# Layer 1 of a two-layer image kernel: ScalarE copies the query of 52 of 64 pairs, and VectorE multiplies the copy from SBUF

## The chip, the cores and the metric

The kernel runs on one core of one Trainium2 chip. The metric is the device time in microseconds (us) of one execution; lower is better. The engines are written as the profile writes them: PE is TensorE, PEld its weight loads, DVE is VectorE, ACT is ScalarE, POOL is GpSimd and SP is SyncE.

## What is computed

Four images of 128 channels and 128 x 128 pixels pass through two layers, each on a group-normed input and with a residual. Layer 0 is a block of layer norms, SiLU, a squared ReLU and a gate. The change touches layer 1 alone, which the reference states so (`xf` is the normed image as 128 channels by pixels, IC is 64):

```python
q = jnp.einsum('jc,bct->bjt', Wq, xf)
k = jnp.einsum('jc,bct->bjt', Wk, xf)
v = jnp.einsum('jc,bct->bjt', Wv, xf)
ek = jnp.exp(k)
eB = jnp.exp(B)
num = jnp.einsum('ji,bit->bjt', eB, ek * v)
den = jnp.einsum('ji,bit->bjt', eB, ek)
out = q * (num / den)
out = jnp.einsum('oj,bjt->bot', Wm, out)
```

## The kernel before

Every engine runs its own written program, and semaphores tie them; nothing is scheduled by a tool. An image is 32 tiles of 512 pixels. Layer 0 is a software pipeline over the tiles (`step(g)` on each engine). Layer 1 has only 64 rows of q, k and v, so it takes two tiles at once, a **pair**: one tile in partitions 0 to 63 of a bank, the other in 64 to 127. An image is 16 pairs. Layer 1 runs in three **bursts** of `layer_1(b, images, g)`: image 0 (16 pairs), image 1 (16 pairs), and images 2 and 3 together (32 pairs, at the end of the program). While a burst runs, layer 0 stands still except for a few pieces at both ends.

For each pair p of a burst:

- PE projects k, v and q of the pair into PSUM banks (the helpers `project`, line 557 where it is by halves, in `pair_round`). q has one bank, `q_bank` (bank 2). The query of pair p-3 is projected in round p, in two halves, the second at the end of the round (`qb_done`). `free_query` says when `q_bank` may be written again.
- ACT turns k into `e` (L852) and v into `vv` (L854), and later copies both outputs of Wm from PSUM to `ys0` and `ys1` (L834).
- POOL multiplies `ev` = e * v (L1015), and adds the two halves of the output into the image (`add_half`, L961).
- PE mixes e into the denominator and ev into the numerator (one numerator bank, two denominator banks). The numerator of the next pair waits for `ratio_ready`, since the bank must be free.
- DVE takes the reciprocal `rec` of the denominator (L1233, 64 times) and makes `ratio` = rec * numerator (L1239).
- `o` = (q + bias) * ratio. This is done in one of two ways. **On DVE** (`output`, L1223): one scalar_tensor_tensor that reads q from PSUM and the ratio from SBUF. **On POOL** (L1025): in this kernel POOL works on SBUF alone, so ACT first copies q with its bias to the single SBUF buffer `q_copy` (L858), and POOL multiplies copy and ratio.
- PE multiplies o by Wm (`last_half`).

DVE's order in the loop is rec of pair p-1, o of pair p-2, ratio of pair p-1. ACT's order in iteration p is: second output copy of pair p-5, e and v of pair p, `q_copy` of pair p-3 if there is one, first output copy of pair p-4. POOL's is: second addition of pair p-5, ev of pair p, o of pair p-3 if it is POOL's, first addition of pair p-4. Each engine works strictly in that order.

Which pairs are POOL's is set by

```python
def on_pool(p, pairs):
    return p % 5 in (1, 3) and 3 <= p < pairs - 4
```

That is pairs 3, 6, 8 and 11 of a burst of 16, and 3, 6, 8, 11, 13, 16, 18, 21, 23 and 26 of the burst of 32: 18 POOL pairs and 46 DVE pairs (a "P pair" and a "D pair" below). In steady flow five pairs make a period: D, D, P, D, P.

Of the kernel before, what the change touches and what calls it, by code (L numbers as in the profile page):

```python
# [42 lines left out]
ALU = mybir.AluOpType  # L43
# [12 lines left out]
PAIRS = TILES // 2  # L56
# [19 lines left out]
def preact_kernel(nc, x, consts, vecs, rows, w_whiten, w_key_t, w_recep_t, w_value_t, w_out_t,  # L76
                  w_qkv_t, b_t, w_m_t, out):
    with ExitStack() as ctx:
        def sb(name, cols, dtype=F32):
            return ctx.enter_context(nc.sbuf_tensor(name, [C, cols], dtype))  # L80

        def sbs(names, cols):
            return [sb(n, cols) for n in names.split()]

        def sems(names):
            return [ctx.enter_context(nc.semaphore(n)) for n in names.split()]
# [17 lines left out]
        bias_qkv = sbs("bias_qkv0 bias_qkv1", 3)  # L104
# [36 lines left out]
        ev, o, q_copy = sbs("ev0 ev1", TILE), sbs("o0 o1", TILE), sb("q_copy", TILE)  # L141
        rec, ratio = sbs("rec0 rec1", TILE), sbs("ratio0 ratio1", TILE)
# [28 lines left out]
        k_half, v_half, q_half, kb_done, vb_done, qb_done, den_done, num_done, ob_done = sems(  # L171
            "k_half v_half q_half kb_done vb_done qb_done den_done num_done ob_done")
        e_ready, v_ready, ev_ready, q_ready, rec_ready, ratio_ready, o_ready, ys_ready, y_ready, last_y_ready = sems(
            "e_ready v_ready ev_ready q_ready rec_ready ratio_ready o_ready ys_ready y_ready last_y_ready")
# [75 lines left out]
        def on_pool(p, pairs):  # L250

            return p % 5 in (1, 3) and 3 <= p < pairs - 4

        def copies_before(b, p, pairs):

            return b * sum(on_pool(i, PAIRS) for i in range(PAIRS)) + sum(on_pool(i, pairs) for i in range(p))

        def rounds_before(b):

# [81 lines left out]
        def _(pe):  # L341
# [159 lines left out]
            def layer_1(b, images, g):  # L501

                pairs = images * PAIRS
                more = b + images < IMAGES

                def need(sem_, count, each=1):
                    pair_wait(pe, sem_, b, count, each)
# [7 lines left out]

                def free_query(p):

                    if on_pool(p - 1, pairs):
                        pe.wait_ge(q_ready, copies_before(b, p, pairs))
                    else:  # L520
                        need(o_ready, p)
# [179 lines left out]
        def _(act):  # L701
# [122 lines left out]
            def layer_1(b, images, g):  # L824

                pairs = images * PAIRS

                def need(sem_, count, each=1):
                    pair_wait(act, sem_, b, count, each)

                def copy(p, h, dst, src):

                    need(ob_done, p * 2 + h + 1, 2)
                    f(dst, src, ACT.Copy).then_inc(ys_ready, 1)  # L834

                act.wait_ge(bias_ready, b + 1)
                def sum_copy(p, r):

                    need(y_ready, (p - 1) * 2 + r + 1, 2)
                    copy(p, r, ys[r][:, :], bank[r][:, :])  # L840

                for p in range(pairs + 1):
                    if pair_on(p, 5, pairs):
                        sum_copy(p - 5, 1)
                    if pair_on(p, 0, pairs):
                        if p == PAIRS:
                            act.wait_ge(bias_ready, b + 2)
                        bias = bias_qkv[p // PAIRS]
                        need(den_done, p - 1)
                        need(ev_ready, p - 1)  # L850
                        need(kb_done, p + 1)
                        f(e[p % 2][:, :], k_of(p)[:, :], ACT.Exp, bias=bias[:, 1:2]).then_inc(e_ready, 1)  # L852
                        need(vb_done, p + 1)
                        f(vv[p % 2][:, :], v_of(p)[:, :], ACT.Identity, bias=bias[:, 2:3]).then_inc(v_ready, 1)  # L854
                    if on_pool(p - 3, pairs):
                        need(qb_done, p - 2)
                        need(o_ready, p - 4)
                        f(q_copy[:, :], q_bank[:, :], ACT.Identity,  # L858
                          bias=bias_qkv[(p - 3) // PAIRS][:, 0:1]).then_inc(q_ready, 1)
                    if images == 1 and p == 0:  # L860
                        tanh(g - 4)
                    if images > 1 and p == 7:
                        scale_weights(b + 1)
                    if pair_on(p, 4, pairs):
                        sum_copy(p - 4, 0)
                    if images == 1 and p == 10:
                        input_affine(g)
                    if images == 1 and p == 12:
                        norm(1, g - 1)
                    if images == 1 and p == 14:  # L870
                        norm(2, g - 2)
                sum_copy(pairs - 4, 1)
                for r in range(2):
                    sum_copy(pairs - 3, r)
                if images == 1:
                    f(warm[:, :], vec[:, 0:1], ACT.Silu)
                    relu(g - 3, 0)
                    for h in range(2):
                        need(y_ready, (pairs - 3) * 2 + h + 1, 2)
                        copy(pairs - 2, h, ys[h][:, :], (bank[7], bank[2])[h][:, :])  # L880
                    silu(g - 1)
                    for h in range(2):
                        copy(pairs - 1, h, e[h][:, :], (bank[4], bank[7])[h][:, :])
                    scaled(g)
                else:
                    need(ob_done, (pairs - 1) * 2, 2)
                    f(e[0][:, :], bank[2][:, :], ACT.Copy).then_inc(ys_ready, 1)
# [156 lines left out]
        def _(dve):  # L1044
            v = nc.vector
# [162 lines left out]
            def layer_1(b, images, g):  # L1208

                pairs = images * PAIRS  # L1210

                def need(sem_, count, each=1):
                    pair_wait(dve, sem_, b, count, each)

                def output(p):

                    q, to = v_bank if p == pairs else q_bank, o[(p - 1) % 2]
                    need(ob_done, (p - 2) * 2, 2)
                    if on_pool(p - 2, pairs):
                        need(o_ready, p - 1)  # L1220
                    need(qb_done, p)
                    need(ratio_ready, p)
                    v.scalar_tensor_tensor(out=to[:, :], in0=q[:, :], scalar=bias_qkv[(p - 1) // PAIRS][:, 0:1],  # L1223
                                           in1=ratio[p % 2][:, :], op0=ALU.add, op1=ALU.mult).then_inc(o_ready, 1)

                if images == 1:
                    moments(1, g - 1)
                    third_stats(g - 2)
                    moments(2, g - 2)
                for p in range(1, pairs + 1):  # L1230
                    need(den_done, p)
                    need(ratio_ready, p - 2)
                    v.reciprocal(rec[p % 2][:, :], den_bank[(p - 1) % 2][:, :]).then_inc(rec_ready, 1)  # L1233
                    if p > 1 and not on_pool(p - 2, pairs):
                        output(p - 1)
                    need(num_done, p)
                    need(rec_ready, p)
                    need(o_ready, p - 2)
                    v.tensor_tensor(ratio[p % 2][:, :], rec[p % 2][:, :], num_bank[:, :], ALU.mult).then_inc(ratio_ready, 1)  # L1239
                    if images > 1 and p == 2:  # L1240
                        stats_taken(b + 1, 1)
                        group_norm(b + 1, 1, 0)
                    if images > 1 and p == 4:
                        group_norm(b + 1, 1, 1, bank[0])
                    if images > 1 and p == 6:
                        group_norm(b + 1, 1, 2)
                    if images > 1 and p == 7:
                        dve.wait_ge(bias_done, b + 2)
                        v.tensor_copy(bias_qkv[1][:, :], bank[0][:, 0:3]).then_inc(bias_ready, 1)
                output(pairs)  # L1250
                if images > 1:
                    for count, tile, y in ((pairs * 2 - 3, pairs * 2 - 4, bank[7]),
                                           (pairs * 2 - 1, pairs * 2 - 1, bank[4]),
                                           (pairs * 2, pairs * 2 - 2, bank[3])):
                        need(ob_done, count, 2)
                        at = tile_at(b * TILES + tile)
                        v.tensor_tensor(at, at, y[:, :], ALU.add).then_inc(last_y_ready, 1)
# [48 lines left out]
```

## Time and profile before

| What | Value |
| --- | --- |
| median of 3 runs | 1594.65 us (1594.58 to 1595.11) |
| the profiled execution's own time | 1594.5 us |
| its span, first to last instruction | 1592.5 us |
| granted TensorE clock, mean | 0.996 |
| busy: PE, DVE, POOL, ACT | 1541.5, 1409.8, 1380.8, 1345.6 us |
| layer-1 bursts, by the first and last DVE reciprocals | 405.4 to 475.5, 789.1 to 859.1, and 1440.1 to 1584.2 us |

The profiled execution took 1594.5 us, of which the span covers 1592.5; the rest lies around it. A busy PE is the union of its matmuls, whose ends are modelled, so the distance between the starts of its matmuls says more than the share. Idle time in brackets at the end of a timeline row is that of the engine just before the instruction, with the releaser of the wait.

### The profile page before, as it was taken

How to read it: one execution, taken by the hardware profiler on the slowest of the kernel's cores; microseconds unless marked ns; L12 is line 12 of the kernel's file. 1: busy time of each engine (PE TensorE's matmuls, PEld its weight loads, DVE VectorE, ACT ScalarE, POOL GpSimd, SP SyncE). 2: the span in 40 equal slices, each digit the busy share in tenths (PEclk: the TensorE clock that was granted, in tenths of full speed). 3: DMA queues.
4: the chain of work that ended last, by engine and by line, in shares of the span. 5: the costliest groups of instructions: out<-in, count | busy, mean ns of one | idle time of the engine just before them, and what ended most of it. 6: DMA issues, size and time to landing. Idle time of an engine off the chain costs nothing.

```text
span 1592.5 us, 30582 instructions
## 1 busy us (share of the span) xinstructions
PE 1541.5 (97%) x8510; PEld 982.8 (62%) x8510; DVE 1409.8 (89%) x4695; ACT 1345.6 (84%) x2858; POOL 1380.8 (87%) x1638
## 2 busy tenths in 40 slices
PE   1899999999999999999999999999999999999998
PEld 1677777777436777777544677777767777763332
DVE  6689999988998999988899999998888888868998
ACT  2799999999668999999866999999999999975664
POOL 0699999999799999999888999999999999975997
PEclk9899999999999999999999999999999999999999
DMA  8300000000163000000036100000000000000323
GB/s 318 135 1 1 1 2 1 1 1 1 65 228 132 1 1 1 1 1 1 1 140 231 54 1 1 1 1 2 1 1 1 1 1 1 1 1 27 133 107 159
DMA packets 13221, 70.23 MB, mean 44 GB/s; under 512 B 1664, under 2 KB 3072, under 8 KB 6144
## 3 DMA queue, kind: packets, MB, share of 16 engines
q1 hardware_dynamic: 12048, 67.61, 11.3%
q8 instruction: 70, 1.15, 0.3%
q14 instruction: 95, 0.78, 0.2%
q10 hardware_dynamic: 1008, 0.70, 0.1%
HBM read 34.74 MB, written 33.55 MB: 43 GB/s over the span
## 4 chain that ended last, share of the span: by engine, by line
PE 86%; POOL 8%; DVE 2%; issue 2%; ACT 1%; DMA 1%; SPq 0%; POOLq 0%; DVEq 0%; ACTq 0%
PE bank L402 28%; PE bank L349 14%; PE bank L345 13%; PE bank L391 9%; PE bank L392 9%; PE bank L393 9%; PE bank L557 3%; POOL xs L961 3%; POOL ev L1015 3%; POOL o L1025 1%; DVE gn_in L1051 1%; DMA xs<-x 1%; DVE rec L1233 1%; DVE halves L1098 0%; SPq L277 0%
## 5 line engine op out<-in xcount | busy, mean ns | idle before, releaser
L912 POOL TENSOR_TENSOR kk<-kk 128x512 f32<-128x512 f32 x512 | 532.3, 1040 | 57.0 <-ACT kk L759 56.8
L402 PE MATMUL bank<-kk,value_t 128*128 128x512 f32 x1024 | 522.6, 593 | 0.0
L759 ACT ACTIVATE kk<-bank,bias_kr 128x512 f32<-128x512 f32 x512 | 336.3, 681 | 8.5 <-PE bank L393 6.4
L391 PE MATMUL bank<-z_hi,wkr_hi 128*128 128x512 f32 x640 | 325.8, 509 | 0.7 <-DVE z_lo L1130 0.5
L392 PE MATMUL bank<-z_hi,wkr_lo 128*128 128x512 f32 x640 | 253.0, 395 | 0.0
L393 PE MATMUL bank<-z_lo,wkr_hi 128*128 128x512 f32 x640 | 252.3, 394 | 0.0
L940 POOL TENSOR_TENSOR rstd<-moment,minus_half 128x8 f32<-128x8 f32 x124 | 203.0, 1637 | 21.9 <-DVE moment L1109 21.4
L1233 DVE RECIPROCAL rec<-bank 128x512 f32<-128x512 f32 x64 | 214.4, 3350 | 2.8 <-PE bank L345 2.8
L738 ACT ACTIVATE normed<-t,shift,rstd 128x128 f32<-128x128 f32 x512 | 211.7, 503 | 2.6 <-POOL shift L955 2.5
L1187 DVE SCALAR_TENSOR_TENSOR bank<-th,bank 128x512 f32<-128x512 f32 x128 | 89.1, 696 | 125.7 <-PE bank L402 125.7
L349 PEld LDWEIGHTS bank<-cst,normed 128*128 128x128 f32 x1024 | 127.7, 141 | 90.7 <-issue 68.2
L402 PEld LDWEIGHTS bank<-kk,value_t 128*128 128x128 f32 x1024 | 164.6, 190 | 17.4 <-issue 5.1
L349 PE MATMUL bank<-cst,normed 128*128 128x128 f32 x1024 | 155.0, 274 | 6.8 <-ACT normed L738 6.8
L961 POOL TENSOR_TENSOR xs<-xs,ys 128x512 f32<-128x512 f32 x120 | 150.6, 1277 | 1.4 <-ACT ys L834 1.4
L768 ACT ACTIVATE u<-bank,rstd 128x128 f32<-128x128 f32 x512 | 145.9, 368 | 6.8 <-DVE bank L1173 3.9
L391 PEld LDWEIGHTS bank<-z_hi,wkr_hi 128*128 128x128 f32 x640 | 121.8, 190 | 46.8 <-issue 30.6
L392 PEld LDWEIGHTS bank<-z_hi,wkr_lo 128*128 128x128 f32 x640 | 121.9, 190 | 42.2 <-issue 30.4
L1173 DVE SCALAR_TENSOR_TENSOR bank<-bank,moment,g_row 128x128 f32<-128x128 f32 x512 | 144.4, 350 | 0.1
L345 PEld LDWEIGHTS bank<-two_out_t,s 128*128 128x128 f32 x1024 | 135.0, 193 | 14.1 <-issue 2.5
L345 PE MATMUL bank<-two_out_t,s 128*128 128x128 f32 x1024 | 137.1, 277 | 1.9 <-ACT s L775 1.9
L393 PEld LDWEIGHTS bank<-z_lo,wkr_hi 128*128 128x128 f32 x640 | 120.6, 189 | 28.1
L1109 DVE BATCH_NORM_AGGREGATE moment<-halves 128x2 f32<-128x9 f32 x1536 | 135.4, 157 | 0.3
(105 smaller groups left out, 3341.8 us busy)
## 6 DMA issues: line engine op xcount, KB each, us to landing
out<-xs SPq DMA_DIRECT2D x30, 1024.0 KB, 3.9
xs<-x SPq DMA_DIRECT2D x24, 1024.0 KB, 4.8
xs<-x SPq DMA_DIRECT2D x15, 512.0 KB, 11.4
out<-xs SPq DMA_DIRECT2D x2, 512.0 KB, 2.6
out<-xs SPq DMA_DIRECT2D x4, 256.0 KB, 2.3
xs<-x SPq DMA_DIRECT2D x2, 256.0 KB, 9.2
key_t<-w_key_t ACTq DMA_DIRECT2D x1, 256.0 KB, 7.7
value_t<-w_value_t SPq DMA_DIRECT2D x1, 256.0 KB, 11.1
```

What stands on the lines that cost most here:

```text
L345: return mm(dst, lhs, rhs, start=True, stop=True)
L349: last = nc.tensor.transpose(dst[:, piece(i)], src[:, piece(i)], ident)
L391: mm(dst, wkr_hi[:, w], z_hi[:, :], start=True, stop=False)
L392: mm(dst, wkr_lo[:, w], z_hi[:, :], start=False, stop=False)
L393: return mm(dst, wkr_hi[:, w], z_lo[:, :], start=False, stop=True)
L402: mm(bank[5][:, :], value_t[:, piece(j)], kk[:, j * TILE:(j + 1) * TILE], start=(j == 0), stop=(j == HJ - 1)).then_inc(v_done, 1)
L738: last = f(normed[i][:, piece(q)], x[:, piece(q)], ACT.Identity, bias=shift[i][:, q:q + 1], scale=rstd[i][:, q:q + 1])
L759: f(kk[:, j * TILE:(j + 1) * TILE], bank[3 + j % 2][:, :], ACT.Relu, bias=bias_kr[:, j:j + 1]).then_inc(relu_ready, 1)
L912: tt(k, k, k, ALU.mult).then_inc(k_ready, 1)
L940: tt(rstd_20[:, :], moment_20[:, 1::2], minus_half[:, :], ALU.pow).then_inc(rstd_ready[0], 1)
L961: tt(y, y, source[:, :], ALU.add).then_inc(y_ready, 1)
L1233: v.reciprocal(rec[p % 2][:, :], den_bank[(p - 1) % 2][:, :]).then_inc(rec_ready, 1)
```

## The change

`copied(p, pairs)` is true for all pairs of a burst but the last four: 12, 12 and 28 pairs, 52 in all. For these ACT now makes `q_copy`, where it did so only for the 18 P pairs, so 34 copies are added. Who computes o stays as it was: `on_pool` is not touched. On the 34 D pairs that are copied, DVE's o becomes a tensor_tensor of `q_copy` and `ratio`, both in SBUF, and waits for `q_ready` in place of `qb_done`; PE may write `q_bank` again once the copy is done. The last four D pairs of each burst (12 in all) are as before. The copy of pair p-3 now waits for o of pair p-4, since there is one buffer.

```diff
--- before.py
+++ after.py
@@ -251,9 +251,13 @@
 
             return p % 5 in (1, 3) and 3 <= p < pairs - 4
 
+        def copied(p, pairs):
+
+            return 0 <= p < pairs - 4
+
         def copies_before(b, p, pairs):
 
-            return b * sum(on_pool(i, PAIRS) for i in range(PAIRS)) + sum(on_pool(i, pairs) for i in range(p))
+            return b * (PAIRS - 4) + min(p, pairs - 4)
 
         def rounds_before(b):
 
@@ -515,7 +519,7 @@
 
                 def free_query(p):
 
-                    if on_pool(p - 1, pairs):
+                    if copied(p - 1, pairs):
                         pe.wait_ge(q_ready, copies_before(b, p, pairs))
                     else:
                         need(o_ready, p)
@@ -852,9 +856,9 @@
                         f(e[p % 2][:, :], k_of(p)[:, :], ACT.Exp, bias=bias[:, 1:2]).then_inc(e_ready, 1)
                         need(vb_done, p + 1)
                         f(vv[p % 2][:, :], v_of(p)[:, :], ACT.Identity, bias=bias[:, 2:3]).then_inc(v_ready, 1)
-                    if on_pool(p - 3, pairs):
+                    if copied(p - 3, pairs):
                         need(qb_done, p - 2)
-                        need(o_ready, p - 4)
+                        need(o_ready, p - 3)
                         f(q_copy[:, :], q_bank[:, :], ACT.Identity,
                           bias=bias_qkv[(p - 3) // PAIRS][:, 0:1]).then_inc(q_ready, 1)
                     if images == 1 and p == 0:
@@ -1218,10 +1222,14 @@
                     need(ob_done, (p - 2) * 2, 2)
                     if on_pool(p - 2, pairs):
                         need(o_ready, p - 1)
-                    need(qb_done, p)
                     need(ratio_ready, p)
-                    v.scalar_tensor_tensor(out=to[:, :], in0=q[:, :], scalar=bias_qkv[(p - 1) // PAIRS][:, 0:1],
-                                           in1=ratio[p % 2][:, :], op0=ALU.add, op1=ALU.mult).then_inc(o_ready, 1)
+                    if copied(p - 1, pairs):
+                        dve.wait_ge(q_ready, copies_before(b, p, pairs))
+                        v.tensor_tensor(to[:, :], q_copy[:, :], ratio[p % 2][:, :], ALU.mult).then_inc(o_ready, 1)
+                    else:
+                        need(qb_done, p)
+                        v.scalar_tensor_tensor(out=to[:, :], in0=q[:, :], scalar=bias_qkv[(p - 1) // PAIRS][:, 0:1],
+                                               in1=ratio[p % 2][:, :], op0=ALU.add, op1=ALU.mult).then_inc(o_ready, 1)
 
                 if images == 1:
                     moments(1, g - 1)
```

Where the instructions stand. First ACT, at the start of image 0's burst, from e of pair 2 on; `e0`, `v0` and `ys0` are the even buffers. Before:

```order
L852 ACTIVATE e0<-bank3,bias_qkv0 128x512 [waits kb_done,ev_ready,den_done]
L854 ACTIVATE v0<-bank4,bias_qkv0 128x512 [waits vb_done]
L852 ACTIVATE e1<-bank3,bias_qkv0 128x512 [waits kb_done,ev_ready,den_done]
L854 ACTIVATE v1<-bank4,bias_qkv0 128x512 [waits vb_done]
L852 ACTIVATE e0<-bank3,bias_qkv0 128x512 [waits kb_done,ev_ready,den_done]
L854 ACTIVATE v0<-bank4,bias_qkv0 128x512 [waits vb_done]
L834 ACTIVATE ys0<-bank0 128x512 [waits ob_done]
L834 ACTIVATE ys1<-bank1 128x512 [waits ob_done]
L852 ACTIVATE e1<-bank3,bias_qkv0 128x512 [waits kb_done,ev_ready,den_done]
L854 ACTIVATE v1<-bank4,bias_qkv0 128x512 [waits vb_done]
L834 ACTIVATE ys0<-bank0 128x512 [waits ob_done,y_ready]
L834 ACTIVATE ys1<-bank1 128x512 [waits ob_done,y_ready]
```

and after the change, from the same instruction:

```order
L856 ACTIVATE e0<-bank3,bias_qkv0 128x512 [waits kb_done,ev_ready,den_done]
L858 ACTIVATE v0<-bank4,bias_qkv0 128x512 [waits vb_done]
L856 ACTIVATE e1<-bank3,bias_qkv0 128x512 [waits kb_done,ev_ready,den_done]
L858 ACTIVATE v1<-bank4,bias_qkv0 128x512 [waits vb_done]
L862 ACTIVATE q_copy<-bank2,bias_qkv0 128x512 [waits qb_done]
L856 ACTIVATE e0<-bank3,bias_qkv0 128x512 [waits kb_done,ev_ready,den_done]
L858 ACTIVATE v0<-bank4,bias_qkv0 128x512 [waits vb_done]
L862 ACTIVATE q_copy<-bank2,bias_qkv0 128x512 [waits o_ready,qb_done]
L838 ACTIVATE ys0<-bank0 128x512 [waits ob_done]
L838 ACTIVATE ys1<-bank1 128x512 [waits ob_done]
L856 ACTIVATE e1<-bank3,bias_qkv0 128x512 [waits kb_done,ev_ready,den_done]
```

The copy of pair 0 (the first `q_copy` row) stands behind v of pair 3, and from pair 1 on each copy stands between v of one pair and `ys0` of another.

Then DVE in the same burst, from the ratio of pair 3 to o of pair 5 (o of pair 3 is POOL's and so is missing here). Before:

```order
L1239 TENSOR_TENSOR ratio0<-rec0,bank6 128x512 [waits o_ready,rec_ready,num_done]
L1233 RECIPROCAL rec1<-bank5 128x512 [waits ratio_ready,den_done]
L1239 TENSOR_TENSOR ratio1<-rec1,bank6 128x512 [waits o_ready,rec_ready,num_done]
L1233 RECIPROCAL rec0<-bank7 128x512 [waits ratio_ready,den_done]
L1223 SCALAR_TENSOR_TENSOR o0<-bank2,bias_qkv0,ratio1 128x512 [waits qb_done,ratio_ready,o_ready,ob_done]
L1239 TENSOR_TENSOR ratio0<-rec0,bank6 128x512 [waits o_ready,rec_ready,num_done]
L1233 RECIPROCAL rec1<-bank5 128x512 [waits ratio_ready,den_done]
L1223 SCALAR_TENSOR_TENSOR o1<-bank2,bias_qkv0,ratio0 128x512 [waits ratio_ready,qb_done,ob_done]
```

and after:

```order
L1247 TENSOR_TENSOR ratio0<-rec0,bank6 128x512 [waits o_ready,rec_ready,num_done]
L1241 RECIPROCAL rec1<-bank5 128x512 [waits ratio_ready,den_done]
L1247 TENSOR_TENSOR ratio1<-rec1,bank6 128x512 [waits o_ready,rec_ready,num_done]
L1241 RECIPROCAL rec0<-bank7 128x512 [waits ratio_ready,den_done]
L1228 TENSOR_TENSOR o0<-q_copy,ratio1 128x512 [waits ratio_ready,q_ready,o_ready,ob_done]
L1247 TENSOR_TENSOR ratio0<-rec0,bank6 128x512 [waits o_ready,rec_ready,num_done]
L1241 RECIPROCAL rec1<-bank5 128x512 [waits ratio_ready,den_done]
L1228 TENSOR_TENSOR o1<-q_copy,ratio0 128x512 [waits q_ready,ratio_ready,ob_done]
```

Nothing moved on DVE: the two o rows (pairs 4 and 5) have the same places, another operation with `q_copy` as its first input, and wait for `q_ready` where they waited for `qb_done`.

## Rows read from the trace of the kernel before

**Rows 1.** The page: the span, and the chain that ended last by engine
```profile
span 1592.5 us, 30582 instructions
...
PE 86%; POOL 8%; DVE 2%; issue 2%; ACT 1%; DMA 1%; SPq 0%; POOLq 0%; DVEq 0%; ACTq 0%
```

**Rows 2.** Windows view, five pairs: us, busy us of PE, PEld, DVE, ACT, POOL; clock, DMA
```profile
431.06:453.19 22.13, 21.92 (x205) 7.45 (x201) 21.60 (x14) 14.70 (x24) 21.10 (x18) 1.00 0.53 193
```

**Rows 3.** Timeline of DVE: start us, us taken, engine, line, operation, [idle before <-releaser]
```profile
431.06 0.75 DVE L1223 SCALAR_TENSOR_TENSOR o<-bank,bias_qkv,ratio 128x512 f32<-128x512 f32 x1
431.74 0.69 DVE L1239 TENSOR_TENSOR ratio<-rec,bank 128x512 f32<-128x512 f32 x1
...
435.61 0.65 DVE L1223 SCALAR_TENSOR_TENSOR o<-bank,bias_qkv,ratio 128x512 f32<-128x512 f32 x1
436.18 0.68 DVE L1239 TENSOR_TENSOR ratio<-rec,bank 128x512 f32<-128x512 f32 x1
```

**Rows 4.** Timeline of PE's matmuls that use the two ratios
```profile
433.20 0.59 PE L345 MATMUL bank<-ev,exp_b 64*64 64x512 f32 x1
...
436.63 1.04 PE L557 MATMUL bank<-xs,qkv_even 64*64 64x512 f32 x8
437.49 0.59 PE L345 MATMUL bank<-e,exp_b 64*64 64x512 f32 x1
```

**Rows 5.** Timeline of POOL over the same pairs
```profile
429.63 2.50 POOL L961 TENSOR_TENSOR xs<-xs,ys 128x512 f32<-128x512 f32 x2
...
433.33 2.50 POOL L961 TENSOR_TENSOR xs<-xs,ys 128x512 f32<-128x512 f32 x2
436.08 1.27 POOL L1015 TENSOR_TENSOR ev<-e,v 128x512 f32<-128x512 f32 x1 [0.25 <-PE bank L345]
```

**Rows 6.** Timeline of ACT over the same pairs
```profile
430.93 0.60 ACT L834 ACTIVATE ys<-bank 128x512 f32<-128x512 f32 x1 [0.56 <-POOL xs L961]
...
439.48 0.69 ACT L858 ACTIVATE q_copy<-bank,bias_qkv 128x512 f32<-128x512 f32 x1 [0.19 <-PE bank L557]
```

**Rows 7.** DVE instructions with two SBUF inputs: source view of L1072, timelines of DVE and POOL
```profile
L1072 DVE SCALAR_TENSOR_TENSOR shift_out<-gn_group,gain_out x4: 148/151/1035, 396.3 to 1468.9; 128x1 f32<-128x1 f32 x4
...
1468.85 1.03 DVE L1072 SCALAR_TENSOR_TENSOR shift_out<-gn_group,gain_out 128x1 f32<-128x1 f32 x1
...
1468.60 1.27 POOL L1015 TENSOR_TENSOR ev<-e,v 128x512 f32<-128x512 f32 x1
1469.83 1.27 POOL L961 TENSOR_TENSOR xs<-xs,ys 128x512 f32<-128x512 f32 x1
...
310.88 0.27 DVE L1064 TENSOR_TENSOR cst<-cst,gn_mv 128x8 f32<-128x8 f32 x1
...
310.09 1.04 POOL L912 TENSOR_TENSOR kk<-kk 128x512 f32<-128x512 f32 x1
```

**Rows 8.** Timelines at the start of bursts one and three: DVE, POOL, PE, PE's weight loads
```profile
412.70 0.65 DVE L1223 SCALAR_TENSOR_TENSOR o<-bank,bias_qkv,ratio 128x512 f32<-128x512 f32 x1
...
417.69 0.75 DVE L1223 SCALAR_TENSOR_TENSOR o<-bank,bias_qkv,ratio 128x512 f32<-128x512 f32 x1 [0.47 <-PE bank L557]
...
413.96 1.27 POOL L1015 TENSOR_TENSOR ev<-e,v 128x512 f32<-128x512 f32 x1 [2.48 <-ACT v L854]
...
415.69 0.59 PE L345 MATMUL bank<-ev,exp_b 64*64 64x512 f32 x1
...
419.99 0.59 PE L345 MATMUL bank<-e,exp_b 64*64 64x512 f32 x1
...
1447.41 0.65 DVE L1223 SCALAR_TENSOR_TENSOR o<-bank,bias_qkv,ratio 128x512 f32<-128x512 f32 x1
...
1448.57 1.26 POOL L1015 TENSOR_TENSOR ev<-e,v 128x512 f32<-128x512 f32 x1 [2.47 <-ACT v L854]
...
1454.34 0.13 PEld L345 LDWEIGHTS bank<-ev,exp_b 64*64 64x64 f32 x1 [0.39 <-DVE ratio L1239]
```

**Rows 9.** Waits view: engine and line that waited, for whom, us, times, longest
```profile
PEld bank L557 <- DVE o L1223: 7.2, 20, 0.7
```

## The prediction, made before the changed kernel ran

> **What bounds the kernel now.** I first read the page: the chain that ended last is 86% PE [rows 1], so a microsecond is worth something only if PE's matmuls start later or earlier for it. Then I took one period of five pairs of layer 1 from the windows view [rows 2]: 22.13 us, of which DVE is busy 21.60 and POOL 21.10, ACT only 14.70. So three engines are close to full there, and ACT has room. Last I read the timelines over one D pair behind a P pair (pair 4 of image 0) and the next D pair (pair 5). DVE does o of pair 4 at 431.06, and the ratio behind it runs from 431.74 to 432.43 [rows 3]; the matmul that needs the bank this ratio frees starts at 433.20 [rows 4]. In the next round the ratio ends at 436.86 [rows 3] and the matmul starts at 437.49 [rows 4]. PE therefore does not wait for DVE in these rounds: DVE is 0.77 and 0.63 us ahead. These two slacks are what the change has to spend.
>
> **What it does, part by part.**
>
> *34 more copies on ACT.* One takes 0.69 us [rows 6], so 5 copies a period in place of 2 add 2.1 to the 14.70 of 22.13 us. That is hidden: ACT's cover is its idle time. If it were gone the price would be up to 34 x 0.69 = 23 us. The output copy behind it gets up to 0.69 later, and POOL's addition with it, but POOL is then still busy with ev.
>
> *The chain query, copy, o.* Before, DVE's o could start when PE ended the query; now 0.69 us of ACT and two semaphores lie between. At pair 4 the round ended just before 430.93, where ACT's output copy stood ready but for POOL's addition [rows 6], so the copy ends at about 431.6 and o comes 0.55 later than 431.06. That is under the slack of 0.77. Cost by itself: 0.
>
> *o from SBUF.* The operation is 512 columns either way: 0.65 to 0.75 us for the old form, 0.69 for a tensor_tensor (the ratio's) [rows 3]. I take 0 to 0.05 us a piece, inside the slack.
>
> *Two SBUF inputs on DVE while POOL works.* This is the term that decides. The trace has few DVE instructions of that kind, all tiny. At 1468.85 a scalar_tensor_tensor of one column took 1.03 us where its median is 0.15: it began 0.25 into POOL's ev (1468.60, 1.27 us) and ended at 1469.88, when ev ended at 1469.87 [rows 7]. At 310.88 a tensor_tensor of 8 columns ended at 311.15, POOL's kk at 311.13 [rows 7]. Both were held to the end of the POOL instruction, though other POOL work stood right behind it (1469.83). Against this stand L1072's short ones (148 ns) [rows 7], which ran beside a POOL power of 8 columns, whose reads are soon over; against a 512-column product this is no counter-example. I take it that o waits for the end of the POOL instruction that is running. The Trainium skill ("SBUF — State Buffer", Who interferes with whom) has this as a rule: a DVE instruction with two SBUF inputs and a GpSimd instruction that reads SBUF exclude each other, and the later one fully blocks; the two rows agree.
>
> Where does POOL stand when an o starts? At pair 4 it is in the second of two additions, which runs to 429.63 + 2.50 = 432.13 [rows 5]. So o starts at 432.13 instead of 431.06, 1.07 later, and the 0.55 of the copy are inside that. The same picture stands behind every P pair among the copied ones: pairs 4, 7, 9 of the short bursts and ten pairs of the long one, 16 in all. The ratio then ends at 432.13 + 0.60 + 0.69 = 433.42, and the matmul of 433.20 slips by 0.2, 0.3 with the hand-over. Price: **0.3 us for each of the 16**.
>
> What is late next: of the 16, 9 are followed by another D pair (4 then 5). DVE, 1.0 late, wants that o at 435.61 + 1.0 = 436.6. POOL was held itself, or not: no row shows a POOL instruction held by DVE, so the bounds are 0 and one o, 0.65 us. Held, ev starts at 432.8 instead of 432.10, and the two additions behind it end at 433.33 + 2.50 + 0.7 = 436.5; then ev of the next pair follows (before: 436.08, waiting for PE [rows 5]) at 436.5. That is a tie with o at 436.6. If POOL is first, o waits until 436.55 + 1.26 = 437.8, the ratio ends at 439.1 and the matmul of 437.49 slips by 1.6 in all; if DVE is first, the ratio ends at 437.9 and it slips by 0.5. Not held, ev starts at 436.4, released by PE, and POOL wins each time. I take held, since what keeps one of two out will keep out the other, and count 5 of the 9 ties as lost, the ends being none and nine: 5 x 1.6 + 4 x 0.5 = 10.0. With the other 7 x 0.3 = 2.1 the steady part is **12.1 us** (none lost: 6.6; all lost: 16.5). By that rule of the Trainium skill POOL is held as well, and the term is 12.1; by the other reading it is 16.5. As a check, POOL's 21.10 us of five pairs plus 3 held o of 0.65 is 23.05 against 22.13: 0.9 a period even if POOL never idled, about 9 us over the ten periods.
>
> *Start of a burst.* The copy of pair 0 stands behind v of pair 3, and POOL's ev of pair 3 starts as soon as that v is done (413.96, 1.27 us) [rows 8]. So o of pair 0 moves from 412.70 to 415.23, 2.5 later, the ratio ends at 416.5, and the matmul of 415.69 slips 0.8. At o of pair 1 DVE had idled 0.47 for PE, so it is 2.05 late there, at 419.75; its ratio ends at 421.05, and the matmul of 419.99 slips to that, 1.1 in all, in bursts one and two. In burst three o moves from 1447.41 to 1449.83, 2.4, and PE already waits for DVE there (1454.34, 0.39 us) [rows 8], so it pays all: 2.4. Together **4.6 us**; without the hold (o right behind the copy, at 414.4 and 1449.0) it would be 0, 0 and some 1.5, and if pair 1 meets POOL's ev too, up to 7.2.
>
> *The bank comes free earlier.* PE's wait for o before the next query, 7.2 us in 20 cases [rows 9], goes. I cost it at 0: these are waits of the weight loads, and the matmuls around one of them keep their distance (436.63, then 437.49, two steps of 0.43) [rows 4].
>
> **Sum** against the profiled execution: 1594.5 + 12.1 + 4.6 = 1611.2, and the median of the runs, 1594.65, is the same within 0.2. I say **1611 us**.
>
> **The rivals.**
>
> 1. *Two SBUF inputs do not meet POOL at this size.* Then only the copy's latency is left, under the slack except at the start of burst three: about 1.5 us, 1596. For it speaks that all held rows are tiny instructions; against it, that they end with POOL's to 0.02 us. 10%.
> 2. *Faster: q_bank comes free earlier.* If PE's 7.2 us of waits for o [rows 9] stop the matmuls, and DVE isn't held, their end gives up to 1594.5 - 7.2 = 1587. It decides where a matmul starts more than 0.43 behind the one before while its load waits for o; at 436.63 none does. 4%.
> 3. *Heavier: no slack helps.* DVE has 0.53 idle us in a period [rows 2], so each hold may go to the end: 16 x 1.07 + 9 x 1.07 + 3 x 2.5 = 34, 1629. For it speaks POOL's account (it is past full), against it the two slacks that I read. 7%.
> 4. *The change does not do what it says.* The order of the instructions shows the copies and the new o where the diff puts them; 0.
>
> **How the numbers follow.** The forecast's mechanism has 79%: with no tie lost and the cheap start it gives 6.6 + 2 = 8.6 us, 1603, with all lost and the dear start 16.5 + 7.2 = 23.7, 1618. I widen it to 1600 and 1622 for the hundredths left out at each of 52 pairs and for POOL's account; this leaves out rivals 1 and 2 and most of 3, some 19%. A measurement of this kernel can tell about 0.2%, 3.2 us, from nothing. Faster: rival 2, 0.04. Same: rival 1 and a little of the rest, 0.11. Slower: 0.85.
>
> **What would show it.** In the profile of the changed kernel: o on DVE of the 34 pairs has two kinds of duration, about 0.7 us where POOL is idle and 1.2 us and more where it isn't, and the long ones end 0.7 behind the end of a POOL instruction. DVE's busy time grows by these holds. ACT's grows by 34 x 0.69 = 23 us with nothing else changed. The first o of a burst starts or ends past POOL's ev of pair 3. A period of five pairs takes 22.6 to 24 us instead of 22.13. The 12 o from PSUM stay at 0.65 to 0.75. It is wrong if the long o do not occur, if the period stays at 22.1, or if PE waits for `q_ready` where it waited for nothing.

## The result, and the profile after

The changed kernel takes 1617.61 us (median of 4, 1616.65 to 1618.34) against 1594.80 for the kernel before on the same chip: 1.0146 times as long, with an interval of 1.0133 to 1.0158, so 22.8 us slower. The forecast was 1611 in 1600 to 1622. The profiled execution took 1617.03 us with a span of 1615.0. Its mean granted clock is 0.999, that of the profiled execution before 0.996. The windows view shows where they differ, before and then after (the clock is the third number from the end):

```profile
50.00:75.00 25.00, 22.37 (x98) 16.55 (x97) 16.61 (x75) 20.39 (x47) 18.43 (x24) 0.80 0.37 127
...
50.00:75.00 25.00, 21.48 (x104) 16.07 (x104) 17.66 (x79) 21.10 (x49) 19.22 (x25) 1.00 0.42 148
```

Part of this stretch, in layer 0, ran at the lower of the clock's two levels before the change and none of it after. The kernel before took 1593.1 to 1594.0 us where its mean clock was 0.998 or more and 1594.2 to 1595.4 at 0.996. So the clock does not explain the loss: between the two profiled executions it hides about 1 us of it.

The page of the changed kernel, span and busy time:

```profile
span 1615.0 us, 30647 instructions
...
PE 1548.7 (96%) x8510; PEld 1000.4 (62%) x8510; DVE 1425.7 (88%) x4695; ACT 1364.2 (84%) x2892; POOL 1393.9 (86%) x1638
```

Against 1592.5 us before, the span grew by 22.5. PE's matmuls are the same 8510. ACT's busy time grew by 18.6 us for 34 copies (their durations alone add up to 23.3; part of that lies over the ends of their neighbours), DVE by 15.9 and POOL by 13.1 with the same number of instructions: 4695 and 1638. Two engines take longer for the same work; that is the first thing to see.

Where it came from, by stretch. From the first reciprocal to the last, the bursts took 70.08, 70.08 and 144.17 us before; now 76.58, 76.63 and 155.17. That is +24.0 us in layer 1 alone, and -1.5 in all the rest, of which 1.0 lies ahead of the first burst, where the clock differs.

DVE's timeline at image 0's burst, with the first o (pairs 0, 1, 2), then pairs 4 and 5, the pairs of [rows 3]:

```profile
413.51 1.31 DVE L1228 TENSOR_TENSOR o<-q_copy,ratio 128x512 f32<-128x512 f32 x1 [1.69 <-ACT q_copy L862]
414.74 0.68 DVE L1247 TENSOR_TENSOR ratio<-rec,bank 128x512 f32<-128x512 f32 x1
...
418.61 1.67 DVE L1228 TENSOR_TENSOR o<-q_copy,ratio 128x512 f32<-128x512 f32 x1
420.20 0.67 DVE L1247 TENSOR_TENSOR ratio<-rec,bank 128x512 f32<-128x512 f32 x1
...
424.06 1.69 DVE L1228 TENSOR_TENSOR o<-q_copy,ratio 128x512 f32<-128x512 f32 x1
425.68 0.68 DVE L1247 TENSOR_TENSOR ratio<-rec,bank 128x512 f32<-128x512 f32 x1
...
429.71 0.69 DVE L1247 TENSOR_TENSOR ratio<-rec,bank 128x512 f32<-128x512 f32 x1
...
433.95 0.97 DVE L1228 TENSOR_TENSOR o<-q_copy,ratio 128x512 f32<-128x512 f32 x1 [0.29 <-ACT q_copy L862]
434.84 0.67 DVE L1247 TENSOR_TENSOR ratio<-rec,bank 128x512 f32<-128x512 f32 x1
...
438.70 1.67 DVE L1228 TENSOR_TENSOR o<-q_copy,ratio 128x512 f32<-128x512 f32 x1
440.30 0.68 DVE L1247 TENSOR_TENSOR ratio<-rec,bank 128x512 f32<-128x512 f32 x1
...
444.33 0.69 DVE L1247 TENSOR_TENSOR ratio<-rec,bank 128x512 f32<-128x512 f32 x1
...
449.48 0.68 DVE L1247 TENSOR_TENSOR ratio<-rec,bank 128x512 f32<-128x512 f32 x1
```

POOL over the same stretch, to be laid beside [rows 5] and [rows 8]:

```profile
413.00 1.27 POOL L1019 TENSOR_TENSOR ev<-e,v 128x512 f32<-128x512 f32 x1 [2.48 <-ACT v L858]
...
423.93 1.27 POOL L1019 TENSOR_TENSOR ev<-e,v 128x512 f32<-128x512 f32 x1 [1.29 <-PE bank L349]
...
431.86 2.51 POOL L965 TENSOR_TENSOR xs<-xs,ys 128x512 f32<-128x512 f32 x2
434.33 1.72 POOL L1019 TENSOR_TENSOR ev<-e,v 128x512 f32<-128x512 f32 x1
...
438.56 1.27 POOL L1019 TENSOR_TENSOR ev<-e,v 128x512 f32<-128x512 f32 x1
```

and ACT (beside [rows 6]):

```profile
412.73 0.68 ACT L862 ACTIVATE q_copy<-bank,bias_qkv 128x512 f32<-128x512 f32 x1
...
433.13 0.69 ACT L862 ACTIVATE q_copy<-bank,bias_qkv 128x512 f32<-128x512 f32 x1 [0.52 <-PE bank L561]
...
437.67 0.69 ACT L862 ACTIVATE q_copy<-bank,bias_qkv 128x512 f32<-128x512 f32 x1 [0.18 <-PE bank L561]
```

Read them together. Call it a tie when DVE's o and POOL's ev want to start at nearly the same moment; who waits has lost it. Take pair 2. POOL's ev started at 423.93 and ends at 425.20; o started 0.13 us behind it, at 424.06, ends at 425.75, 0.55 behind the end of ev, and so took 1.69 us for 0.62 us of work. Pair 1 (418.61) is the same. At pair 4, o waits first 0.29 us for the copy (433.13 + 0.69 = 433.82), starts at 433.95, is held until POOL's second addition ends at 431.86 + 2.51 = 434.37, and ends at 434.92. At pair 5, ev starts at 438.56 and o at 438.70: again 1.67 us. Now look at ev of 434.33: it took 1.72 us where each other takes 1.27. It had started while DVE's o was running (to 434.92) and was held in its turn. So the exclusion works both ways, and each side gives its time where it comes second.

The tile view of o, with the forms and durations (ns min/median/max):

```profile
L1228 DVE TENSOR_TENSOR o<-q_copy,ratio x34: 623/968/1695, 413.5 to 1593.1; 128x512 f32<-128x512 f32 x34
...
L1231 DVE SCALAR_TENSOR_TENSOR o<-bank,bias_qkv,ratio x12: 644/650/752, 472.0 to 1608.0; 128x512 f32<-128x512 f32 x12
```

Of the 34 new o, 3 took 0.62 to 0.63 us, 16 took 0.96 to 0.97 (all behind a POOL pair), 3 took 1.30 to 1.31 (the first of each burst), and 12 took 1.52 to 1.70. The 12 from PSUM are as before. Added up, DVE's 46 o take 49.3 us against 32.4, and 29 POOL instructions are over 1.4 us, by 13.1 us together. DVE's idle time ahead of o went from 1.9 to 11.4 us, and ahead of the ratio from 5.8 to 4.0. These three, 16.9 + 9.5 - 1.8 = 24.6, account for the 24.0 of the bursts.

Who waits for whom, in the waits view, the first line before the change, the others after it:

```profile
PEld bank L345 <- DVE ratio L1239: 8.9, 26, 0.8
...
PEld bank L349 <- DVE ratio L1247: 50.6, 56, 1.8
...
PE bank L349 <- DVE ratio L1247: 12.8, 16, 0.9
DVE o L1228 <- ACT q_copy L862: 11.0, 19, 1.7
```

PE's loads waited 8.9 us for the ratio before, in 26 cases, and now 50.6 in 56, with 12.8 more of its matmuls. So in the bursts PE now waits for DVE, and DVE in its turn for the copy (11.0 us) and, inside its o, for POOL.

A period of five pairs (windows view, beside [rows 2]):

```profile
433.95:457.77 23.82, 22.81 (x204) 10.19 (x200) 23.03 (x13) 16.33 (x27) 22.44 (x18) 1.00 0.57 211
```

From the start of one ratio to that of the next, the intervals of a period are 5.46, 4.03, 5.15, 4.03 and 5.15 us (from the rows above, 434.84 to 440.30 to 444.33 to 449.48, and so on), 23.8 in all. Before they were 4.44, 4.14, 4.63, 4.29 and 4.63, 22.13 in all. From here on such sums are the measure for an experiment in steady flow: "period" is the last one of the long burst, and "start" the first three intervals of image 0's burst (14.14 us before, 17.80 after).

### The profile page after: what moved, and what is told of

It is laid out like the page before. It is cut to its first block and busy times, and to the rows that moved or that the text cites. A ratio compares the mean times of both kernels' runs of the same rounds, so it can differ in the third digit from the quotient of the medians.

```text
span 1615.0 us, 30647 instructions
## 1 busy us (share of the span) xinstructions
PE 1548.7 (96%) x8510; PEld 1000.4 (62%) x8510; DVE 1425.7 (88%) x4695; ACT 1364.2 (84%) x2892; POOL 1393.9 (86%) x1638
## 3 DMA queue, kind: packets, MB, share of 16 engines
q1 hardware_dynamic: 12048, 67.61, 11.2%
## 5 line engine op out<-in xcount | busy, mean ns | idle before, releaser
L965 POOL TENSOR_TENSOR xs<-xs,ys 128x512 f32<-128x512 f32 x120 | 156.3, 1324 | 1.6 <-ACT ys L838 1.6
```

The source lines that it names most:

```text
L965: tt(y, y, source[:, :], ALU.add).then_inc(y_ready, 1)
```

## The experiments

Each is timed against the kernel before on the same chip. Two questions were open after the traces: how much belongs to the second SBUF input and how much to the way query, copy, o; and whether the places add up. "Bursts" is what the three bursts of the profiled execution, first to last reciprocal, took more than before. It is free of what the clock did in layer 0, so two runs of different chips are better compared by it than by their medians.

| Run | ratio to before (interval) | us | start | period | bursts |
| --- | --- | --- | --- | --- | --- |
| before | 1 | 1593.7 | 14.14 | 22.13 | 0 |
| the change | 1.0146 (1.0133 to 1.0158) | 1617.6 | 17.80 | 23.79 | 24.0 |
| e1_chain | 1.0076 (1.0059 to 1.0093) | 1606.3 | 15.36 | 22.85 | 11.2 |
| e2_port | 1.0059 (1.0043 to 1.0076) | 1602.7 | 14.12 | 23.14 | 8.6 |
| e9_one_sbuf | 1.0001 (0.9991 to 1.0010) | 1593.9 | 14.12 | 22.14 | 0.0 |
| e3_behind_p | 1.0050 (1.0033 to 1.0067) | 1601.3 | 14.13 | 22.98 | 7.4 |
| e4_behind_d | 1.0018 (1.0008 to 1.0027) | 1596.8 | 14.14 | 22.13 | 2.2 |
| e5_first | 1.0057 (1.0041 to 1.0074) | 1602.8 | 17.81 | 22.14 | 9.3 |
| e6_copy_early | 1.0095 (1.0079 to 1.0112) | 1609.4 | 14.67 | 23.82 | 15.7 |
| e7_dve_first | 1.0081 (1.0064 to 1.0098) | 1606.3 | 15.75 | 22.96 | 13.5 |
| e8_halves | 1.0116 (1.0099 to 1.0133) | 1612.1 | 16.32 | 23.70 | 17.2 |
| e10_both | 1.0057 (1.0040 to 1.0074) | 1602.9 | 14.73 | 22.95 | 9.4 |
| e11_not_behind_p | 1.0022 (1.0012 to 1.0031) | 1597.8 | 14.73 | 22.34 | 3.8 |

(The kernel before was run with each: its medians are 1593.4 to 1593.7 on the four chips of the experiments, and 1594.8 beside the change.)

**The copy and its waits alone (e1_chain).** DVE reads the query from PSUM again, behind the same copies; PE must then wait for o before it writes the bank.

```diff
-                    if copied(p - 1, pairs):
+                    if on_pool(p - 1, pairs):
                         pe.wait_ge(q_ready, copies_before(b, p, pairs))
...
                         dve.wait_ge(q_ready, copies_before(b, p, pairs))
-                        v.tensor_tensor(to[:, :], q_copy[:, :], ratio[p % 2][:, :], ALU.mult).then_inc(o_ready, 1)
+                        v.scalar_tensor_tensor(out=to[:, :], in0=q[:, :], scalar=bias_qkv[(p - 1) // PAIRS][:, 0:1],
+                                               in1=ratio[p % 2][:, :], op0=ALU.add, op1=ALU.mult).then_inc(o_ready, 1)
```

Expected:

> All 52 copies on ACT and DVE's wait for q_ready stay, but DVE's o reads the query from PSUM again (one SBUF input), and PE waits for o before it writes q_bank on DVE pairs. Theory (two SBUF inputs meet POOL): almost all of the +22.8 us is gone, 1594 to 1598 us. Rival (the latency query, copy, o): it stays, 1612 to 1618 us.

Measured: 12.6 us slower than before, between the two: neither theory nor rival holds alone. DVE's timeline at pairs 4 and 5:

```profile
432.88 0.75 DVE L1228 SCALAR_TENSOR_TENSOR o<-bank,bias_qkv,ratio 128x512 f32<-128x512 f32 x1 [0.50 <-ACT q_copy L862]
433.54 0.68 DVE L1248 TENSOR_TENSOR ratio<-rec,bank 128x512 f32<-128x512 f32 x1
...
437.41 0.75 DVE L1228 SCALAR_TENSOR_TENSOR o<-bank,bias_qkv,ratio 128x512 f32<-128x512 f32 x1
438.07 0.68 DVE L1248 TENSOR_TENSOR ratio<-rec,bank 128x512 f32<-128x512 f32 x1
```

No o is held: all 34 take 0.65 to 0.75 us, and no ev is over 1.30. But DVE idles 0.50 us for the copy behind a POOL pair, and the start is 1.2 us longer. So the latency is no free ride. This run has a cost of its own, PE's wait for o before the bank:

```profile
PEld bank L561 <- DVE o L1228: 30.5, 32, 1.9
```

That is 30.5 us of waits of the loads against 7.2 before [rows 9]. How much of it reaches the time is not shown, so 12.6 is an upper end for the latency, not its price in the change.

**Two SBUF inputs alone (e2_port), and its control (e9_one_sbuf).** The kernel before, with DVE's o of the 34 pairs as a product of a constant tile in SBUF, with the old waits and no copy. In the control the other input is the query's bank in PSUM. The first leaves the query out of those outputs, the second the ratio.

```diff
+                    if p - 1 < pairs - 4:
+                        v.tensor_tensor(to[:, :], key_t[:, :], ratio[p % 2][:, :], ALU.mult).then_inc(o_ready, 1)
+                    else:
...
-                        v.tensor_tensor(to[:, :], key_t[:, :], ratio[p % 2][:, :], ALU.mult).then_inc(o_ready, 1)
+                        v.tensor_tensor(to[:, :], key_t[:, :], q[:, :], ALU.mult).then_inc(o_ready, 1)
```

> The kernel before, but DVE's o of the 34 pairs is a tensor_tensor of a constant SBUF tile (key_t) and the ratio, with the old waits and no added copy; the query is left out of those outputs. Theory: +14 to +20 us (the start of the bursts is cheaper, since the first o is not late), 1609 to 1615, with o of 0.96 and 1.67 us. Rival (latency of the copy): 1595, o at 0.63 to 0.7 us.

> As e2_port, but the second input of the 34 tensor_tensor is the query's PSUM bank in place of the ratio, so that only one input lies in SBUF; all waits stay (the ratio is left out of those outputs). Theory (it is the second SBUF input that POOL excludes): the time of the kernel before, 1593 to 1596 us, o at 0.6 to 0.75 us, no POOL product over 1.4 us. Rival (the hold comes with the operation tensor_tensor or with key_t): 1600 to 1604.

Durations of o on DVE and of ev on POOL, tile views, first of e2_port:

```profile
L1224 DVE TENSOR_TENSOR o<-key_t,ratio x34: 620/692/1620, 411.6 to 1577.4; 128x512 f32<-128x512 f32 x34
...
L1015 POOL TENSOR_TENSOR ev<-e,v x64: 1265/1280/1752, 403.7 to 1582.8; 128x512 f32<-128x512 f32 x64
```

and of e9_one_sbuf:

```profile
L1224 DVE TENSOR_TENSOR o<-key_t,bank x34: 622/686/689, 413.4 to 1571.5; 128x512 f32<-128x512 f32 x34
...
L1015 POOL TENSOR_TENSOR ev<-e,v x64: 1267/1276/1297, 405.5 to 1576.5; 128x512 f32<-128x512 f32 x64
```

The same operation on as many columns, in the same places with the same waits: with both inputs in SBUF up to 1.62 us and POOL's ev up to 1.75, with one in PSUM 0.62 to 0.69 and at most 1.30. The time is 9.0 us over before in one and within 0.1% in the other. This settles what excludes what: the second SBUF input, not the operation. It is less than expected (9 instead of 14 to 20), for two reasons in the intervals: the start costs nothing here, and behind a DVE pair o starts 0.06 us ahead of ev and is not held; the tie goes to DVE, and ev is held (e2_port, pair 5):

```profile
435.36 0.62 DVE L1224 TENSOR_TENSOR o<-key_t,ratio 128x512 f32<-128x512 f32 x1
...
435.42 1.69 POOL L1015 TENSOR_TENSOR ev<-e,v 128x512 f32<-128x512 f32 x1 [0.24 <-PE bank L345]
```

Behind a POOL pair o takes 1.54 to 1.62, a hold of 0.9 to 1.0 us. That is near the 1.07 of the prediction, since no copy comes first.

**By place (e3_behind_p, e4_behind_d, e5_first).** The change for some pairs only; `copied` is true for the POOL pairs and these:

```diff
-            return 0 <= p < pairs - 4
+            return on_pool(p, pairs) or (0 <= p < pairs - 4 and p > 2 and p % 5 in (2, 4))
```

and `p > 2 and p % 5 == 0` or `p < 3` in place of the last condition (16, 9 and 9 pairs; `copies_before` counts them).

> The change only for the 16 copied DVE pairs that stand behind a POOL pair; the other 18 are as before. Theory: each o is held by the second addition, 0.3 us of matmul time each, +3 to +8 us, 1598 to 1603. If the costs were additive by pair it would be 16/34 of 22.8, +10.7 us, 1605.

> The change only for the 9 copied DVE pairs 5, 10, ... that stand behind another DVE pair in steady flow. Theory: DVE is not late there by itself, o finds POOL 0.22 us before the end of an addition, and the slack takes it: 1594 to 1596 us. Additive: 9/34 of 22.8, +6 us, 1601; if the tie with ev is lost even so, +9 us, 1604.

> The change only for pairs 0, 1 and 2 of each burst (9 of the 34). Theory: DVE loses at the first o what it lost in the full change, 2.4 us for copy and ev, then 0.2 and 1.0; +2.5 to +3.5 us for each burst of which later slack takes some: 1600 to 1604. Additive by pair: +6 us, 1600, which this run cannot tell apart; its intervals between ratios can.

The 16 pairs cost 0.85 us a period by themselves, 7.6 us in all. The 9 in steady flow cost nothing in most periods, which their DVE rows show:

```profile
431.64 0.69 DVE L1247 TENSOR_TENSOR ratio<-rec,bank 128x512 f32<-128x512 f32 x1
...
435.91 0.69 DVE L1228 TENSOR_TENSOR o<-q_copy,ratio 128x512 f32<-128x512 f32 x1 [0.31 <-ACT q_copy L862]
436.52 0.68 DVE L1247 TENSOR_TENSOR ratio<-rec,bank 128x512 f32<-128x512 f32 x1
...
440.55 0.69 DVE L1247 TENSOR_TENSOR ratio<-rec,bank 128x512 f32<-128x512 f32 x1
```

The interval 436.52 less 431.64 is 4.88 instead of 4.44, but the next is 4.03 and the one behind it 4.44, so that five again make 22.13: the kernel before has room in a period, and this loss fits into it. (Its 1596.8 us, 3 over before, are above the 1594 to 1596 expected; 1.9 of the 3 lie in the long burst, nearly all at two places, and at one of them an o does lose to ev and takes 1.52 us.) In the full change the same nine pairs add 0.81 a period, 23.79 over 22.98: there DVE has no room left and is late, and meets ev. The first three pairs cost 3.67 us in the first three intervals of a short burst, the same as in the full change; the whole burst is 3.2 longer, as later intervals give some back. The costs are not additive by place: the three parts add up to about 19 us in the bursts, and the whole change costs 24.0.

**The start (e6_copy_early).** ACT copies the query of pair 0 ahead of e of pair 3:

```diff
                         bias = bias_qkv[p // PAIRS]
+                        if p == 3:
+                            query_copy(0)
                         need(den_done, p - 1)
```

> The whole change, but ACT copies the query of pair 0 before e and v of pair 3. Theory: o of pair 0 no longer waits for that v and meets no ev, so the first interval between ratios falls from 6.9 to about 4.5 us; what comes behind is unchanged: -3 to -6 us against the full change, 1611 to 1614. Rival (PE holds the start of a burst anyway): no more than -1.

```profile
410.40 0.69 ACT L850 ACTIVATE q_copy<-bank,bias_qkv 128x512 f32<-128x512 f32 x1 [0.17 <-PE bank L349]
...
412.88 0.63 DVE L1234 TENSOR_TENSOR o<-q_copy,ratio 128x512 f32<-128x512 f32 x1
...
418.65 0.69 DVE L1234 TENSOR_TENSOR o<-q_copy,ratio 128x512 f32<-128x512 f32 x1 [1.29 <-ACT q_copy L850]
```

The copy is done at 411.09, and o of pair 0 follows DVE's reciprocal at once and takes 0.63 us. It gives 8.2 us back (8.3 in the bursts), more than expected: of the 3.66 us of a short burst's start 3.13 go. The next o then waits 1.29 us for its own copy. The ties of pairs 1 and 2 are still met, but now DVE wins them, and POOL's ev is held in its place:

```profile
418.75 1.73 POOL L1025 TENSOR_TENSOR ev<-e,v 128x512 f32<-128x512 f32 x1 [3.34 <-PE bank L349]
...
423.13 0.63 DVE L1234 TENSOR_TENSOR o<-q_copy,ratio 128x512 f32<-128x512 f32 x1
...
423.04 1.85 POOL L1025 TENSOR_TENSOR ev<-e,v 128x512 f32<-128x512 f32 x1
```

Look at the last two. By its row ev started 0.09 us ahead of o, and yet o took its bare 0.63 us and ev paid. So who started first by the rows decides only where the rows lie further apart. In the traces of these runs DVE went first in all 19 meetings in which o started 0.05 to 0.12 us ahead, and in 6 of the 9 in which it started 0.07 to 0.09 behind; from 0.13 behind on POOL always did.

**Who goes first (e7_dve_first).** Nothing is taken away; POOL waits for o before the ev that meets it (in the full change most of these had started 0.13 to 0.15 us ahead):

```diff
                         need(v_ready, p + 1)
+                        if p in (4, 5) or (p > 5 and p % 5 == 3 and p - 3 < pairs - 4):
+                            need(o_ready, p - 2)
```

> The whole change, and POOL waits for o before ev where the two started 0.15 us apart (behind pairs 1, 2, 5, 10, ...), so DVE goes first. Theory (the one that starts first excludes the other for a whole instruction, and DVE is what PE waits for): those 13 intervals fall from 5.46 to about 4.5 us, -9 to -13 us against the full change, 1604 to 1608. Rival (POOL is the bound, and pays for what DVE gains): -3 us or less.

DVE's o of pairs 1 and 5, and POOL's ev that meet o of pairs 4 and 5:

```profile
418.41 0.62 DVE L1230 TENSOR_TENSOR o<-q_copy,ratio 128x512 f32<-128x512 f32 x1
...
436.70 0.62 DVE L1230 TENSOR_TENSOR o<-q_copy,ratio 128x512 f32<-128x512 f32 x1
...
432.29 1.75 POOL L1021 TENSOR_TENSOR ev<-e,v 128x512 f32<-128x512 f32 x1
...
437.49 1.27 POOL L1021 TENSOR_TENSOR ev<-e,v 128x512 f32<-128x512 f32 x1 [0.98 <-DVE o L1230]
```

o takes 0.62, the interval falls from 5.46 to 4.41, and ev comes 0.98 later at no cost that shows: the period, 22.96, is that of e3_behind_p (22.98), where these pairs are not changed at all. About 11 of the 22.8 us (11.3 between the medians, 10.6 in the bursts) came from which of two instructions started first, by 0.15 us. The ev of 432.29 is not among those told to wait, and is held to 1.75 by the o of pair 4.

**How long the hold lasts (e8_halves).** ev in two instructions of 256 columns:

```diff
+                        for h in (slice(0, TILE // 2), slice(TILE // 2, TILE)):
+                            last = tt(ev[p % 2][:, h], e[p % 2][:, h], vv[p % 2][:, h], ALU.mult)
+                        last.then_inc(ev_ready, 1)
```

> The whole change, with POOL's ev made by two instructions of 256 columns instead of one of 512. Theory (the hold ends with the POOL instruction that is running, not with POOL's work): the o of pairs 1, 2, 5, 10, ... takes about 1.0 to 1.15 us in place of 1.67, and their intervals fall from 5.46 to about 4.9 us; against it stands POOL's fixed time of 64 more instructions: 1609 to 1615. Rival (DVE waits until POOL has nothing queued): o stays at 1.67 us.

```profile
417.94 1.12 DVE L1230 TENSOR_TENSOR o<-q_copy,ratio 128x512 f32<-128x512 f32 x1
...
417.79 1.86 POOL L1020 TENSOR_TENSOR ev<-e,v 128x256 f32<-128x256 f32 x2 [3.05 <-PE bank L349]
```

o of pair 1 takes 1.12 us instead of 1.67: it slips in between the halves (about 0.7 us each where nothing holds them), of which the second is held, 1.86 for both. The hold ends with the instruction that runs. The run gives 5.5 us back by its median, 6.9 in the bursts of its profiled execution. Not all of that is the shorter hold: of the nine such o in steady flow four took 1.04 to 1.20 us, near what was expected, and five took 0.62, as DVE won those ties.

**Both mendings, and what is left (e10_both, e11_not_behind_p).** e10_both has the two edits of e6 and e7; e11_not_behind_p also leaves the 16 pairs behind a POOL pair in PSUM.

> The whole change with both mendings: the first query copied ahead of e and v of pair 3, and DVE's o ahead of POOL's ev in the 13 places. Theory: what is left is the 0.5 us of each of the 16 pairs behind a POOL pair (copy's latency, partly under a hold), 1599 to 1603 us, so still slower than the kernel before. Rival (some cost is of another kind): over 1605.

> As e10_both, but the 16 pairs behind a POOL pair keep the query in PSUM: the copy is used for the POOL pairs and for 18 DVE pairs, with both mendings. Theory (in e10_both all that is left in steady flow is those 16): the bursts of 16 pairs come back to 70.1 to 71 us from 71.9, the whole to 1594 to 1597 us. Rival (the copies or the earlier or later ev cost something of their own): 1600 and over.

e10_both gives 14.7 of the 22.8 us back, less than 8.2 + 11.3, as either edit alone already takes the loss from the ties of pairs 1 and 2. In it the period is that of e3_behind_p, 22.95 and 22.98, so in steady flow what is left stands at the 16 pairs, where the copy comes 0.3 to 0.5 us late and the hold follows. Without them 4.2 us remain, 0.8 above the upper end of what was expected (1594 to 1597); the start of the bursts (14.73 against 14.14 us) and 0.2 a period are among them. What makes them is left open. No version came out faster than the kernel before.

## Why the prediction was right or wrong

- **The deciding term held.** Two held instructions of one and of eight columns [rows 7] foretold the hold at 512. e2_port against e9_one_sbuf shows that hold alone, and the after profile shows it in both directions. Why the short rows of L1072 were not held stays an argument: no run tests it. By the Trainium skill ("SBUF — State Buffer", Who interferes with whom) the later of the two fully blocks; the trace agrees, with the ev of 1.72 us for the side that no row of before had shown. Which of the two is the later one is not safe to read from rows that start less than 0.1 us apart (e6_copy_early). That I took POOL as held was right.
- **The start, 4.6 us, was too small: 10.0.** This is the mis-sized term. The first three intervals grew by 3.66 and 3.72 us in the short bursts, where 1.1 each was forecast, and by 2.6 in the long one, where 2.4 was. The first o moved as worked out (first interval 6.87 instead of 4.44, the 2.4 us). The ties of pairs 1 and 2 with ev were left out, or put down as a dear end for pair 1 alone; both were lost in the short bursts, each interval 1.05 to 1.07 us over DVE's own 4.41.
- **The steady part, 12.1 us, measured 14.0** (the 24.0 of the bursts less that start). Its two prices were near: a period with the tie won was to cost 0.8 and costs 0.85 (e3_behind_p), with the tie lost 1.9 and costs 1.66. I had counted 5 of 9 ties as lost; 8 were. That it came out only 1.9 short is partly luck: more ties were lost, at a lower price each, and at the pairs behind a POOL pair the picture was partly another: o waits 0.29 us for the copy and 0.42 for POOL, not 1.07 for POOL.
- **"Cost by itself: 0" for the chain query, copy, o was wrong.** The 0.55 us were about right (e1_chain: 0.50 of idle), the slack was not: e1_chain, without any hold, is 12.6 us slower, of which its own waits of PE for o may have a part. I let 0.77 us of DVE's lead pay at each pair anew. A lead is spent once: if DVE is the nearly full engine, it does not come back. What a period can take is DVE's time in it: its own intervals without waits are 4.41 for a pair with o and 4.03 without (e7_dve_first), 3 x 4.41 + 2 x 4.03 = 21.3 of 22.13, so 0.8 us. The losses in the full change are then 0.74 + 0.74 + 1.05 = 2.5 (5.15, 5.15 and 5.46 less 4.41), less 0.8, 1.7 a period, which is what was measured. The same account gives 0.8 for e3_behind_p (0.93 + 0.73 - 0.8), measured 0.85. Rival 1, priced at 1596 with no hold, would have been about 10 us short if e1_chain is its measure.
- **Rival 2** (the bank comes free earlier) brought nothing that any run shows; **rival 3** (34 us) took slack as nothing and went too far the other way.
- ACT's 34 copies were put at 0 for their work. In e4_behind_d, with 9 of them, most periods take what they took before; for all 34 no run parts the work from the latency.
- **The signs.** The period (23.8) and the 12 o from PSUM came as foretold. The o had more than two kinds of duration: 16 of 34 took 0.96 to 0.97 us, under the 1.2 given for a held one, since the copy's wait covers a part of the hold. And PE's loads did wait for `q_ready`, 3.7 us in 13 cases, against 1.9 in 7 before, never over 0.3 us.

## What to carry to other kernels

Before an operand is moved from PSUM to SBUF to "unburden" DVE, count the SBUF inputs of the instruction. With two, it and GpSimd's products and additions on SBUF ran one after the other here, and where both engines are nearly full they queue for each other. Where they must meet, let the engine that others wait for start first: a wait on the other one was worth about 11 us here and cost no work. And a lead of one engine over another pays for one delay; for a delay in every round, add up the fuller engine's own time over a period.

## What the runs showed of the hardware that was new to me

- A GpSimd product of 512 columns that starts while a DVE product with two SBUF inputs runs takes 1.72 us instead of 1.27; both are recorded as running all the while, so busy time on either side hides the wait. DVE's rows show no idle time before the held o.
- DVE gets in between two GpSimd instructions that follow each other without a gap: o of pair 4 between the addition that ended at 434.37 and ev of 434.33, and likewise in the other 15 places of that kind (16 ev of 1.72 to 1.74 us).
- A start that is 0.07 to 0.09 us earlier by the rows does not settle who goes first: o won 6 of 9 such meetings, none from 0.13 us on (see e6_copy_early).
- The form of o matters by hundredths: at its shortest 0.62 us for a tensor_tensor with one input in PSUM (e9_one_sbuf), 0.65 for the scalar_tensor_tensor [rows 3].
